# Attention with three score banks, and VectorE's extra instructions one to a step

## The diff under test

- The scores go to three banks (0, 1, 5 in turn, the last head of a batch to bank 1), where they went to two; PV keeps one bank (4) instead of two.
- The first half of PV's result is copied out by ScalarE in step 15, where VectorE did it in step 13; the second by VectorE in step 6 of the next batch, where it was step 5.
- The later parts of a batch's end move to steps 8 (transpose), 9 (division), 11, 12, 13 (bias) and 14 (addition); in layer 0 the addition is in step 11, two after the division.
- Layer 0's product of the mask, which stood ahead of step 0, is made for the next batch in steps 3 and 5, in two buffers in turn. VectorE's last two batches are unrolled for it.
- GpSimd splits in steps 4, 6, 7, 8, 10, 12, 13, 14, where it did in the even steps from 0; it copies the values in steps 9 and 11.

```diff
+        SBANKS = [(0, 1, 5)[k % 3] for k in range(NH - 1)] + [1]
+        SBACK = [min(d for d in range(1, NH) if SBANKS[(k - d) % NH] == SBANKS[k]) for k in range(NH)]
 ...
-            reached(pe, s.sm, b, NH, k - 1)
+            reached(pe, s.sm, b, NH, k - SBACK[k] + 1)
 ...
-                mm = pe.matmul(psum[:, k % 2, qt * SEQ:qt * SEQ + n], q[:, qt * P:(qt + 1) * P], kk[:, 0:n],
+                mm = pe.matmul(psum[:, SBANKS[k], qt * SEQ:qt * SEQ + n], q[:, qt * P:(qt + 1) * P], kk[:, 0:n],
 ...
             if g % 2 == 0:
-                reached(pe, s.oc, b, 2, g // 2 - 1)
+                reached(pe, s.oc, b, 2, g // 2)
 ...
+        def ocopy_act(act, layer, b):
+            s = att[layer]
+            act.wait_ge(s.av, b * QUAD + 2)
+            reached(act, s.ot, b, 1, 0)
+            act.activation(OTs[:, 0:2, :], psum[:, 4, :].rearrange("p (g t) -> p g t", g=2), ACT.Copy
+                           ).then_inc(s.oc, 1)
 ...
-        OCOPY_AT = (PV_AT01 + QUAD, PV_AT01 + 3 * QUAD - NH)
-        OTRANS_AT = OCOPY_AT[1] + 1
-        YNORM_AT, YTRANS_AT, WO_AT = OTRANS_AT + 1, OTRANS_AT + 3, OTRANS_AT + 5
+        SPLIT_AT = (4, 6, 7, 8, 10, 12, 13, 14)
+        OCOPY_AT = (PV_AT01 + QUAD + 2, PV_AT01 + 3 * QUAD - NH + 1)
+        OTRANS_AT, YNORM_AT, YTRANS_AT, WO_AT, YB_AT, XADD_AT = 8, 9, 11, 12, 13, 14
 ...
+        def bias0_dve(dve, b, r, qt):
+            dve.tensor_tensor((biasB if r else biasL)[:, qt, :], causal0[:, qt, :], maskf[:, bs(b)], ALU.mult
+                              ).then_inc(own_bias, 1)
 ...
                 if layer == 0 and k == 0:
-                    reached(dve, att[0].sm, b, NH, 0)
-                    for qt in range(TPB):
-                        ins = dve.tensor_tensor(biasL[:, qt, :], causal0[:, qt, :], maskf[:, bs(b)], ALU.mult)
-                    ins.then_inc(own_bias, 1)
-                    dve.wait_ge(own_bias, b + 1)
-                max_dve(dve, layer, b, k)
+                    dve.wait_ge(own_bias, b * TPB + TPB)
+                max_dve(dve, layer, b, k, r)
+            if cur and layer == 0 and k in (3, 5) and not (isinstance(b, int) and b == BATCH - 1):
+                bias0_dve(dve, b + 1, 1 - r, (k - 3) // 2)
 ...
-            if later and k % 2 == 0:
-                split_pool(pool, layer, b + 2, k // 2)
+            if later and k in SPLIT_AT:
+                split_pool(pool, layer, b + 2, SPLIT_AT.index(k))
```

More of the change, by code:

```diff
@@ L140, in build @@
         w_now = Pf[:, 1948:1950].bitcast(U32)
+        biasB = arena[:, 2560:3072].rearrange("p (q k) -> p q k", q=TPB)
         KTa = arena[:, 0:4096].rearrange("p (c t) -> p c t", c=DC)
@@ L500, in scores_pe, with max_dve @@
                 n = keys_of(layer, qt)
-                mm = pe.matmul(psum[:, k % 2, qt * SEQ:qt * SEQ + n], q[:, qt * P:(qt + 1) * P], kk[:, 0:n],
+                mm = pe.matmul(psum[:, SBANKS[k], qt * SEQ:qt * SEQ + n], q[:, qt * P:(qt + 1) * P], kk[:, 0:n],
                                start=True, stop=True)
             mm.then_inc(s.s, 1)
-        def max_dve(dve, layer, b, k):
+        def max_dve(dve, layer, b, k, r=0):
             s = att[layer]
@@ L517, in max_dve @@
                 n = keys_of(layer, qt)
-                ins = dve.tensor_tensor_reduce(Srow[:, k % RS, qt, 0:n], psum[:, k % 2, qt * SEQ:qt * SEQ + n],
-                                               biasL[:, qt, 0:n], -1.0, 3.0e38, ALU.add, ALU.min,
+                ins = dve.tensor_tensor_reduce(Srow[:, k % RS, qt, 0:n], psum[:, SBANKS[k], qt * SEQ:qt * SEQ + n],
+                                               (biasB if layer == 0 and r else biasL)[:, qt, 0:n], -1.0, 3.0e38, ALU.add, ALU.min,
                                                nmax[:, k % RS, qt:qt + 1])
@@ L617, in pv_pe @@
                     p0 = 2 * P if kt else 0
-                    mm = pe.matmul(psum[32 * j:32 * j + 32, 4 + g // 2, g % 2 * SEQ + q0:g % 2 * SEQ + SEQ],
+                    mm = pe.matmul(psum[32 * j:32 * j + 32, 4, g % 2 * SEQ + q0:g % 2 * SEQ + SEQ],
                                    Vpad[:, r, kt, k, :],
@@ L622, in pv_pe, with ocopy_dve @@
             mm.then_inc(s.av, 1)
-        def ocopy_dve(dve, layer, b, half):
+        def ocopy_act(act, layer, b):
             s = att[layer]
[L626 to L629, removed]
+            act.wait_ge(s.av, b * QUAD + 2)
+            reached(act, s.ot, b, 1, 0)
+            act.activation(OTs[:, 0:2, :], psum[:, 4, :].rearrange("p (g t) -> p g t", g=2), ACT.Copy
+                           ).then_inc(s.oc, 1)
+        def ocopy_dve(dve, layer, b):
+            s = att[layer]
+            dve.wait_ge(s.av, b * QUAD + QUAD)
+            dve.tensor_copy(OTs[:, 2:4, :], psum[:, 4, :].rearrange("p (g t) -> p g t", g=2)).then_inc(s.oc, 1)
         def otrans_pe(pe, layer, b):
@@ L689, in final_pe, with yb_dve @@
             mm.then_inc(s.wo, 1)
+        def yb_dve(dve, layer, b):
+            s = att[layer]
+            dve.wait_ge(s.wo, b + 1)
+            dve.tensor_tensor(xtmp[:, :, :], psum[:, 6, :].rearrange("p (q d) -> p q d", q=TPB),
+                              bo_bc[:, {1: 0, 3: 2}[layer], :].unsqueeze(1).broadcast_to([P, TPB, D]), ALU.add
+                              ).then_inc(s.fin, 1)
         def xadd_dve(dve, layer, b):
@@ L694, in xadd_dve @@
             xb = X[:, bs(b, TPB), :]
-            if not layer:
+            if layer:
+                dve.wait_ge(s.fin, b + 1)
+                dve.scalar_tensor_tensor(out=xb, in0=xtmp[:, :, :], scalar=tg[:, layer:layer + 1], in1=xb,
+                                         op0=ALU.mult, op1=ALU.add).then_inc(x_upd, 1)
+            else:
                 dve.wait_ge(s.yn, b + 1)
                 dve.tensor_tensor(xb, xtmp[:, :, :], xb, ALU.add).then_inc(x_upd, 1)
[L698 to L705, removed]
         own_bias = sem("bias0")
         PV_AT01 = T_LAG + QUAD
-        OCOPY_AT = (PV_AT01 + QUAD, PV_AT01 + 3 * QUAD - NH)
-        OTRANS_AT = OCOPY_AT[1] + 1
-        YNORM_AT, YTRANS_AT, WO_AT = OTRANS_AT + 1, OTRANS_AT + 3, OTRANS_AT + 5
+        SPLIT_AT = (4, 6, 7, 8, 10, 12, 13, 14)
+        OCOPY_AT = (PV_AT01 + QUAD + 2, PV_AT01 + 3 * QUAD - NH + 1)
+        OTRANS_AT, YNORM_AT, YTRANS_AT, WO_AT, YB_AT, XADD_AT = 8, 9, 11, 12, 13, 14
         def att_step_pe(pe, layer, b, pair, r, k, cur, prev):
@@ L741, in att_step_act @@
                 ycopy_act(act, layer, b - 1)
+            if cur and k == OCOPY_AT[0]:
+                ocopy_act(act, layer, b)
+        def bias0_dve(dve, b, r, qt):
+            dve.tensor_tensor((biasB if r else biasL)[:, qt, :], causal0[:, qt, :], maskf[:, bs(b)], ALU.mult
+                              ).then_inc(own_bias, 1)
         def att_step_dve(dve, layer, b, pair, r, k, cur, prev):
@@ L745, in att_step_dve @@
                 if layer == 0 and k == 0:
-                    reached(dve, att[0].sm, b, NH, 0)
-                    for qt in range(TPB):
-                        ins = dve.tensor_tensor(biasL[:, qt, :], causal0[:, qt, :], maskf[:, bs(b)], ALU.mult)
-                    ins.then_inc(own_bias, 1)
-                    dve.wait_ge(own_bias, b + 1)
-                max_dve(dve, layer, b, k)
+                    dve.wait_ge(own_bias, b * TPB + TPB)
+                max_dve(dve, layer, b, k, r)
+            if cur and layer == 0 and k in (3, 5) and not (isinstance(b, int) and b == BATCH - 1):
+                bias0_dve(dve, b + 1, 1 - r, (k - 3) // 2)
             if prev and k == OCOPY_AT[1]:
-                ocopy_dve(dve, layer, b - 1, 1)
-            if cur and k == OCOPY_AT[0]:
-                ocopy_dve(dve, layer, b, 0)
+                ocopy_dve(dve, layer, b - 1)
             if prev and k == YNORM_AT:
                 ynorm_dve(dve, layer, b - 1)
-            if prev and k == (WO_AT + 1 if layer else YNORM_AT + 1):
+            if prev and layer and k == YB_AT:
+                yb_dve(dve, layer, b - 1)
+            if prev and k == (XADD_AT if layer else YNORM_AT + 2):
                 xadd_dve(dve, layer, b - 1)
@@ L763, in att_step_pool, with att_loop @@
                 diff_pool(pool, layer, b, k - 1)
-            if later and k % 2 == 0:
-                split_pool(pool, layer, b + 2, k // 2)
-            if nxt and k in (11, 13):
-                values_pool(pool, layer, b + 1, 1 - r, (k - 11) // 2)
-        def att_loop(eng, layer, step, last=WO_AT + 2, eng_stats=False):
+            if later and k in SPLIT_AT:
+                split_pool(pool, layer, b + 2, SPLIT_AT.index(k))
+            if nxt and k in (9, 11):
+                values_pool(pool, layer, b + 1, 1 - r, (k - 9) // 2)
+        def att_loop(eng, layer, step, last=XADD_AT + 1, eng_stats=False):
             for r in range(2):
@@ L772, in att_loop @@
                     step(eng, layer, r, 0, r, k, True, r > 0)
-            with eng.Fori(1, BATCH // 2) as i:
+            with eng.Fori(1, BATCH // 2 - (1 if eng_stats else 0)) as i:
                 for r in range(2):
@@ L776, in att_loop @@
```

(7 more changed lines are left out.)

## The program it belongs to

```python
scores = jnp.einsum('hbqd,hbkd->hbqk', q, k) / scale
mask = jnp.logical_and(values_mask[None, :, None, :], causal[None, None])
weights = jax.nn.softmax(scores - NEG_BIAS * mask.astype(jnp.float32), axis=-1)
out = jnp.einsum('hbqk,hbkd->hbqd', weights, v)
```

## Baseline

| | |
|---|---|
| median of 3 runs | 2800.93 us (2800.54 to 2811.37) |
| profiled execution, its span | 2796.09 us, 2794.3 us |
| mean granted clock of TensorE | 0.921 |
| first and last start of the scores' VectorE line 518 | 57.2 and 2389.9 us |
| busy: PE, DVE, ACT, POOL | 2335.8, 1097.3, 952.9, 646.0 us |

### Profiler output for the unedited kernel

How to read it: one execution, slowest core, us unless ns; L and a number is a source line. 1 busy time by engine, 2 the same in 40 slices (tenths; PEclk the granted TensorE clock), 3 DMA queues, 4 the chain that set the end, 5 groups by cost and what they waited for, 6 DMA issues and landing times.

```text
span 2794.3 us, 39835 instructions
## 1 busy us (share of the span) xinstructions
PE 2335.8 (84%) x12748; PEld 1710.8 (61%) x12748; DVE 1097.3 (39%) x3421; ACT 952.9 (34%) x2221; POOL 646.0 (23%) x855
## 2 busy tenths in 40 slices
PE   3887587899999948999988799999996599539992
PEld 2564365557777735666665566688883266428882
DVE  5787467312221244554545511110006567502212
ACT  2774366111111114544445211122223277302220
POOL 2762385310000040000000040000005176141004
PEclk7998799799999978999999799999998799769996
DMA  6680674113444440000000210045542466035554
GB/s 140 110 183 17 96 120 77 59 53 118 180 172 158 176 129 28 1 1 1 0 1 1 79 68 32 0 165 190 193 158 68 67 104 101 2 138 189 201 180 124
DMA packets 134384, 271.34 MB, mean 97 GB/s; under 512 B 14096, under 2 KB 118588, under 8 KB 125696
## 3 DMA queue, kind: packets, MB, share of 16 engines
q1 hardware_dynamic: 115840, 117.65, 19.6%
q0 software_dynamic: 18432, 152.33, 14.7%
HBM read 214.04 MB, written 56.36 MB: 97 GB/s over the span
## 4 chain that ended last, share of the span: by engine, by line
PE 68%; DVE 7%; POOL 7%; DMA 7%; issue 6%; ACT 4%; DVEq 0%; SPq 0%; POOLq 0%; ACTq 0%
PE psum L1701 17%; PE psum L1712 12%; PE psum L1512 7%; PE psum L1526 6%; PE psum L1001 3%; PE psum L1046 2%; PE psum L1113 2%; DMA parts<-HT 2%; PE psum L558 2%; PE psum L1061 2%; DMA arena<-yrows,Srow 2%; PE psum L618 2%; POOL arena L1671 2%; PE psum L847 2%; PE psum L994 2%
## 5 line engine op out<-in xcount | busy, mean ns | idle before, releaser
L1701 PE MATMUL psum<-arena 128*128 128x256 f32 x2224 | 496.4, 382 | 7.0 <-DMA arena<-in_f3r,Srow 4.6
L1701 PEld LDWEIGHTS psum<-arena 128*128 128x128 f32 x2224 | 416.7, 191 | 79.1 <-issue 16.4
L1712 PE MATMUL psum<-arena 128*128 128x256 f32 x1504 | 348.2, 384 | 0.0
L1712 PEld LDWEIGHTS psum<-arena 128*128 128x128 f32 x1504 | 275.3, 190 | 54.5 <-issue 22.3
L518 DVE CUSTOM_DVE_ANT_0 Srow<-psum,biasL 128x256 f32<-128x256 f32 (+1 forms) x768 | 265.9, 397 | 106.8 <-PE psum L501 100.1
L1767 DVE TENSOR_TENSOR arena<-arena,psum 128x256 f32<-128x256 f32 x224 | 94.3, 421 | 481.0 <-ACT arena L1745 481.0
L571 ACT ACTIVATE PTb<-psum 128x512 f32<-128x512 f32 (+1 forms) x384 | 209.9, 557 | 123.0 <-PE psum L558 120.6
L558 PE MATMUL psum<-ident,Srow 128*128 128x128 f32 x1408 | 226.1, 280 | 27.5 <-POOL Srow L532 11.5
L501 PE MATMUL psum<-arena 96*128 96x256 bf16 (+1 forms) x768 | 148.6, 277 | 94.8 <-DMA arena<-parts 65.3
L1654 POOL COPY Srow<-Srow 128x1 uint32 (+1 forms) x64 | 11.8, 184 | 934.3 <-ACT arena L1726 484.6
L1745 ACT ACTIVATE arena<-psum 128x256 f32<-128x256 f32 x224 | 85.6, 382 | 345.7 <-PE psum L1701 331.5
(11 more groups left out here) (262 smaller groups left out, 3193.2 us busy)
## 6 DMA issues: line engine op xcount, KB each, us to landing
arena<-parts SPq DMA_DIRECT2D x288, 128.0 KB, 5.9
arena<-xrows SPq DMA_DIRECT2D x64, 256.0 KB, 2.8
yrows<-arena SPq DMA_DIRECT2D x64, 256.0 KB, 2.1
parts<-HT SPq DMA_DIRECT2D x32, 384.0 KB, 3.1
parts<-arena SPq DMA_DIRECT2D x16, 384.0 KB, 3.2
xrows<-arena SPq DMA_DIRECT2D x1, 5888.0 KB, 22.5
arena<-in_f2s SPq DMA_DIRECT2D x2, 2180.0 KB, 11.0
arena<-in_w SPq DMA_DIRECT2D x6, 512.0 KB, 3.8
```

The source lines that it names most:

```text
L1701: mm = pe.matmul(psum[0:w, bank + n % 2, 0:GT], wv[:, kc, k * P:k * P + w], XT[:, s, kc, :], start=(kc == 0), stop=(kc == DC - 1))
L1712: mm = pe.matmul(psum[:, 4 + s, t * D:(t + 1) * D], hidT[0:w, k, t * P:(t + 1) * P], d[0:w, k, :], start=(k == 0), stop=(k == nf - 1))
```

## Timing with the edit

The edit saved 0.59% of the run time.

The changed kernel takes 2785.75 us (median of 7 runs, 2776.82 to 2793.61) against 2800.93 us of the kernel before (7 runs, 2796.93 to 2811.37): ratio 0.9941, 95% interval 0.992 to 0.9963. That is 15 us, half of the 29 us that were forecast.

A forecast was written before the change was run, and what follows sets the result against it. No engine full, steps held up by engines waiting in program order, ScalarE having most to do in layer 0. 14 us (layer 0) plus 16 us (layers 1, 3) made 30, 2801 to 2771; predicted 2772, 8 in 10 between 2752 and 2794.

The forecast's parts named there:

- the later splitting: GpSimd waits 3.13 us in step 0 with step 1's subtraction behind it; splitting from step 4 removes that wait from its way.
- The mask product: Holds VectorE 1.68 us where the next layer 0 batch's scores begin; moved ahead and cut in two, it leaves the chain.
- The third bank: TensorE's score loads wait 66.8 us for a bank; another bank and one-instruction extras should remove about half.
- The floor: An added copy of about 0.56 us lifts ScalarE's load to some 17.2 us; a layer 0 batch can hardly go below.
- The rival of the prediction: ScalarE is the limit: its step 15 copy delays exponentials and PV, ending at 2817 us; slower by over 0.5%: 0.07.
- The term that failed: Layers 1 and 3, without mask product: about 1 us won per batch, 16 us for sixteen.
- the direction: Whole kernel: faster by over 0.5%, chance 0.79.
- its 14: Layer 0's attention: 1.8 us won per batch, 14 us for eight.
- three stalls: Layer 0 batch, about 3 us of stalls: VectorE's mask product, GpSimd's wait for split parts, TensorE's wait for a bank.

## Looking back

### Why the kernel became faster, and only by half of the forecast

**The gain is the later splitting.** GpSimd used to begin splitting the operands of two batches ahead in step 0 and stood there until the DMA queue had written the parts of the batch before (3.13 us in one batch of layer 0); its subtraction for the softmax stood behind it in program order, and TensorE's transposes need that subtraction. Moving the splitting to step 4 and later took this away. With GpSimd's old order alone put back (the splitting, and the copies of the values), the kernel took 2793.6 us instead of 2785.75, and layer 0's attention 159.3 us, where four kernels with the late splitting there took 147.6 to 150.9 (158.6 before the change); TensorE's transposes waited 12.7 us in 100 us for GpSimd, where it is 5.0. This step of the prediction was right: without the late splitting the rest of the change wins nothing in layer 0. That the late splitting would have won it alone is not shown, as it was not put into the kernel before by itself. There the transposes waited only 5.5 us in 100 us for GpSimd, but VectorE 10.8 us for PV's result, half of which the change gave to ScalarE to copy; that copy was not put back either. In layer 3 the late splitting pays only in the first two batches (together 37.1 us in the changed kernel, 39.8 with GpSimd's old order, 42.5 before the change). Later on the wait was there too, but little hung on it: in 120 us of layer 3 before the change GpSimd waited 9.9 us for the DMA, and TensorE's weight loads 3.5 us for GpSimd.

**The mask product was all but off the path.** The prediction counted its 1.68 us in front of each batch of layer 0, 13 us in eight. Put back alone, it left the kernel at 2784.9 us and layer 0 at 151.6 us, against 147.6 to 150.9 in kernels without it: 0.7 to 4 us more. That the five steps between a maximum and its transposes give room for it is the likely reason, but was not tried by itself.

**The third bank removed waits, not time.** Forecast was half of the 66.8 us that TensorE's weight loads waited for a bank; the change took a quarter (50.5 us), and with two banks again (68.7 us) the kernel took 2787.2 us: no difference that the runs can tell. With GpSimd's old order put back these waits were the shortest of all, 35.7 us, in a kernel 8 us slower.

**The floor was put on the wrong engine.** The prediction said that no engine is full, took ScalarE for the one with the most to do and gave a batch of layer 0 a floor of 17.2 us by it. TensorE has the most: by the profile, which models the ends of matmuls, it was busy 87.7 of 100 us in layer 0 before and 90.2 after, VectorE 80.5 and 85.6, ScalarE 73.4 and 80.5; in layer 3 TensorE was busy 111 of 120 us before, ScalarE 90. In layer 0 the slip is small: that share of a batch's 20.08 us is 17.6 us, an estimate. In layer 3 the busy share of 0.93 leaves about 1.5 us of a batch of 20.85, also an estimate, and the forecast wanted two thirds of that. The rival of the prediction, ScalarE's new copy delaying PV's next quarter, did not come: the copy took 0.59 us, and the profile of the changed kernel shows nothing that waited for it.

**The term that failed is that of layers 1 and 3**, 1 us for each of 16 batches. It had no row of its own, as the batch that was looked at is one of layer 0, and it set no cost for the steps that were moved. Layer 1 lost 0.7 us and layer 3 won 4.1, where 8 us each were forecast. Two things the change itself set up took it back:
- In layer 1, the addition to `X` (VectorE, two operands in SBUF) now meets GpSimd's last subtractions. It takes 2.2 us where it takes 0.75 undisturbed, five times, and TensorE then waits over 2 us for a bank. With one operand moved to PSUM and every step left where it is, all these additions took 0.75 us, layer 1 144.8 us instead of 153.7, and the kernel 2775.4 us, ratio 0.9917 to the kernel before, where it was 0.9941. Layer 1 is then 8.2 us shorter than before the change, the 1 us a batch that was forecast: the collision took back all of it.
- In layers 1 and 3, the product with Wo stands one step behind the transposes it needs, where it was two; TensorE's matmuls wait 0.70 us for ScalarE's copy at each of 16 products. With that wait all but removed by the order inside a step, layer 3 fell from 163.3 to 161.1 us, 6.3 less than before the change. Putting the chain one step earlier instead moved the wait to the copy before it, and layer 3 took 168.5 us. What holds the rest of layer 3's term is not shown, and the two remedies were not run together.

**Behind layer 3** another 7.9 us were lost in the profiled execution: the granted clock of TensorE stayed at 1.2 GHz in the products after the attention, where before it had risen to 2.4 GHz for some microseconds. In the kernel with the chain moved a step earlier it rose again, and that stretch took 404.4 us, as before the change (404.0). With the splitting, the mask product, the banks, the operand or the order in step 11 changed, the stretch took 410.3 to 411.9 us. Why it rises in some and not in others was not settled, and each kernel was seen in one profiled execution only. That it belongs to the change is not shown: the mean granted clock also differs between executions of one kernel, and the seven of the changed kernel reach from 2776.8 us at 0.921 to 2793.6 us at 0.917. The profiled execution of the kernel before (2796.1 us at 0.921) is 4.8 us faster than its median, so the 10.3 us between the two profiled spans and the 15 us between the medians are not the same quantity.

The prediction's two clear hits are the direction and the splitting. Layer 0 came to 11.0 us of its 14 (7.7 us with the longest of the four kernels that have its program as changed). It was counted from three stalls, and two of them brought nothing that could be told when put back alone; that the size came near is in part luck. The total of 15 us lies inside the range and at half the point forecast.

### What to carry to other kernels

A wait is worth what the fullest engine loses by it: look at whether TensorE's own wait follows it, since GpSimd's wait cost 8 to 12 us in layer 0 and next to nothing in later batches of layer 3. When an instruction is moved, look at what GpSimd runs in the new step: a VectorE instruction with two operands in SBUF went from 0.75 to 2.2 us there, and one operand in PSUM cured it without moving anything. And when stages are moved together, keep the distance of every pair: one step less between a copy and its reader cost 0.5 us a batch in layer 3.

### What the runs showed of the hardware that was not expected

An addition of 128x512 float32 on VectorE lasted 0.75 us undisturbed and 2.18 to 2.34 us in layer 1 of the changed kernel, where it was issued while a subtraction of GpSimd ran. With the transposes first in step 11 it lasted 2.55 to 3.33 us there. It lasted 0.75 us beside the same subtractions once one operand lay in PSUM. The two splitting subtractions lasted 2.28 us either way, so in layer 1 VectorE alone paid, and it waited not only for the one that ran but for the two row subtractions that followed. In layer 3 the addition was issued first, and GpSimd paid: its row subtraction took 1.49 us, and 1.04 us with the operand in PSUM. The changed kernel, then that one:

```profile
2265.47 0.75 DVE L715 SCALAR_TENSOR_TENSOR X<-xtmp,tg,X 128x512 f32 x1
...
2265.64 1.49 POOL L540 TENSOR_TENSOR Srow<-Srow,nmax 128x512 f32<-128x512 f32 x1 [1.28 <-DVE nmax L523]
```

```profile
2257.68 0.75 DVE L715 SCALAR_TENSOR_TENSOR X<-psum,tg,X 128x512 f32 x1
...
2257.84 1.04 POOL L540 TENSOR_TENSOR Srow<-Srow,nmax 128x512 f32<-128x512 f32 x1 [1.35 <-DVE nmax L523]
```

As to the Trainium skill, page "SBUF — State Buffer", section "Who interferes with whom", a VectorE instruction with at most one SBUF input, outside its two-port modes, does not contend with GpSimd; that agrees with the 0.75 us and the 1.04 us. The mask product (two SBUF operands) shows the same as the addition, 2.54 us for the pair against about 0.42 us for an undisturbed half.
